# Gated cross-attention with a top-2 expert layer: routing taken into the attention, in one program instead of three stages

### What does this kernel compute?

```
x   = x + tanh(g_xattn) * ((softmax(q k^T) v) Wo)      # q from layernorm(x), k and v from ctx; 16 heads of 128
hs  = layernorm(x)                                     # 4 x 512 tokens of 512
p   = softmax(hs @ router.T)                           # 8 experts
s, e = top_k(p, 2);  s = s / sum(s)
for each of the 2 x 2048 (token, expert) pairs, sorted by expert:
    gate, up = columns 0::2 and 1::2 of (hs[token] @ gate_up[e])   # 512 -> 2 x 256
    row      = (up * silu(gate)) @ down[e]                         # 256 -> 512
    out[token] += row * s
x   = x + tanh(g_ffn) * out
```

### Which lines change?

Attention, routing and the expert tiles are now one program block. The rows of batches 0 to 2 are routed in slots 7 to 11 of the next batch: a table `ROUTING` adds to those slots the load of the batch's rows, its layernorm, transposes, logits, picks, ranks and masks. Each batch's picks are ranked against running counts, and a slot is now known by expert and place, so that the token of each place is added up over the batches; the last batch is routed after the last slot, from the accumulator in SBUF. The expert weights are loaded in units of two pieces into memory of their own that lies over buffers of attention, and are loaded during and behind the last slots; all splits are made after attention. The transposes on VectorE that prepare the next batch ("flip") move from slots 9 to 14 to slots 5, 6 and 12 to 14.

```diff
-def route(...): ...          # a block of its own, 16 tiles
-def expert_tiles(...): ...   # a block of its own
+        ROUTING = {
+            7: [(("k", 0), [("h_stats", (0, 1))]), (("q", 0), [("h_stats", (2, 3))]), (("v", 2), [("h_aggr", 0)])],
+            8: [(("q", 0), [("h_std", 0)]), (("v", 2), [("h_rstd", 0), ("h_rows", (0, 1))])],
+            9: [(("k", 0), [("h_rows", (2, 3))]), (("t", 0), [("h_store", 0)]),
+                (("v", 0), [("h_turn", 0)]), (("pv", 0), [("logits", 0)]),
+                (("pv", 1), [("h_turn", 1)]), (("pv", 2), [("logits", 1)]),
+                (("pv", 3), [("h_turn", 2)]), (("q", 0), [("logits", 2)]),
+                (("pv", 4), [("h_turn", 3)]), (("pv", 6), [("logits", 3)])],
+            10: [(("norm", 0), [("counts", 0)]), (("k", 0), [("convert", 0), ("pick_first", 0)]),
+                 (("q", 0), [("pick_second", 0)]), (("wqk", 0), [("second_exp", 0)]), (("v", 2), [("gains", 0)]),
+                 (("pv", 6), [("ranks", 0)]), (("v", 3), [("ranks_read", 0)])],
+            11: [(("k", 0), [("place", 0)]),
+                 (("q", 0), [("mark", 0), ("mark", 1), ("mark", 2)]), (("pv", 4), [("add_mark", 0), ("add_mark", 1), ("add_mark", 2)]),
+                 (("v", 2), [("mark", 3), ("mark", 4), ("mark", 5)]), (("pv", 6), [("add_mark", 3), ("add_mark", 4), ("add_mark", 5)]),
+                 (("ot", 0), [("mark", 6), ("mark", 7)]), (("v", 3), [("add_mark", 6), ("add_mark", 7), ("fold", 0)])]}
...
+            def turn_rows(c, t, rows, bank):
+                pe.wait_ge(h_ready, QT * c + t + 1)
+                for k in range(KT):
+                    ins = pe.transpose(bank[:, k * P:(k + 1) * P], rows[:, t, k * P:(k + 1) * P], ident[:])
+                ins.then_inc(hT_done, 1)
+
+            def logits_of(c, t, turned_rows, out):
+                pe.wait_ge(hT_ready, QT * c + t + 1)
+                for k in range(KT):
+                    ins = pe.matmul(out, turned_rows[:, k * P:(k + 1) * P], rT[:, k], start=k == 0, stop=k == KT - 1)
+                ins.then_inc(logits_done, 1)
+            def ranks(c):      # 8 products
+            def add_mark(c, i):  # 1 product
...
+            # sync: loads of the expert weights
+                if n == N - 1:
+                    sp.wait_ge(proj_done, units_before(N - 1))
+                    load_experts(0, 2)
+                load_wo(n)
+                if n == N - 1:
+                    load_experts(2, 3)
...
+            load_experts(3, 5)      # after the last scores
+            sp.wait_ge(turned, ST)
+            sp.wait_ge(pv_done, ST * N)
+            load_experts(5, 8)
...
+            # gpsimd, after attention
+            make_counts(B - 1)
+            for u in range(WEIGHT_UNITS):          # 24
+                if u not in UNITS_OF_DVE:          # 15 to 23
+                    w_low(u)
+            tiles["gpsimd"](pool, slots_ready, experts_listed)
...
+            # scalar, after attention
+            h_std(B - 1)
+            act.wait_ge(out_bank_free, 1 + QT * N)
+            nc.scalar.dma_start(x2_v[B - 1], acc[:]).then_inc(acc_moved, 16)
+            act.wait_ge(counts_ready, B)
+            for u in range(0, 4):
+                w_high(u)
+            for t in range(QT):
+                act.wait_ge(hT_done, QT * (B - 1) + t + 1)
+                high(last_hT[:, t], turn_banks[t], hT_ready)
+            act.wait_ge(h_ready, QT * B)
+            nc.scalar.dma_start(h_v[B - 1], last_h[:]).then_inc(last_h_stored, 16)
+            for u in range(4, 12):
+                w_high(u)
+            second_exp(B - 1)
+            for u in range(12, WEIGHT_UNITS):
+                w_high(u)
+            tiles["scalar"](act)
...
+            # vector, after attention
+            h_aggr(c)
+            convert(c)
+            h_rstd(c)
+            for t in range(QT):
+                h_row(c, last_h, acc, t)
...
+            dve.wait_ge(acc_moved, 16 * 2 * B)
+            pick_first(c, ps_oT[:, 0:QT * E].rearrange("p (t e) -> p t e", t=QT))
+            pick_second(c)
+            gains(c)
+            read_ranks(c)
+            place(c)
+            for i in range(MARKS):      # 8
+                mark(c, i)
+            map_tiles(d)
+            fold(c)
+            list_slots(d)
+            list_experts(d)
+            for u in UNITS_OF_DVE:
+                w_low(u)
+            tiles["vector"](dve)
...
+            # tensor, ahead of the first expert tile
+            pe.wait_ge(weights_low_pool, WEIGHT_UNITS - len(UNITS_OF_DVE))
+            pe.wait_ge(weights_low_dve, len(UNITS_OF_DVE))
+            pe.wait_ge(experts_listed, 2)
+            tiles["tensor"](pe)
```

More of the change, by code:

```diff
@@ L54, in attention @@
     MOVED = 16 * NB * NB
+    E = router.shape[0]
+    F = gate_up.shape[2] // 2
+    FT = F // P
+    KW = KT + FT
+    T = B * SQ
+    CHOICES = 2
+    TILES = CHOICES * T // P + E - 1
+    MARKS = CHOICES * QT
+    MARK_RING = 4
+    RANGE = 2 * T
+    UNIT = 2
+    WEIGHT_UNITS = E * KW // UNIT
+    UNITS_OF_DVE = (15, 16, 17, 18, 19, 20, 21, 22, 23)
+    NEVER = -3.0e38
+    ROUND = 1.5 * 2 ** 23
+    FIRST_ROUTED = 7
     assert SQ == 512 and HALF == 512 and D == 512 and QT == 4 and KT == 4 and H % GROUP == 0 and ST == 8
+    assert F == 256 and E * T == P * P and KW % UNIT == 0 and KT % UNIT == 0
     x_v = x.rearrange("b (t p) d -> b p t d", p=P)
@@ L80, in sem @@
             return stack.enter_context(nc.semaphore(name))
+        acc = sb("acc", [P, QT, D])
         ident = sb("ident", [P, P])
[L83 to L89, removed]
+        columns = sb("columns", [P, 6])
+        gate, tanh_gate, eps, ffn_gate, tanh_ffn, spare = (columns[:, i:i + 1] for i in range(6))
         ln_stats = sb("ln_stats", [P, QT, 6])
@@ new lines, in flamingo_block @@
+        stage_flat = stage[:].rearrange("p f t d -> p (f t d)")
+        wv_flat = wv_raw[:].rearrange("p k d -> p (k d)")
+        moved_flat = moved[:].rearrange("p a t k j -> p (a t k j)")
+        last_probs = stage_flat[:, 0:QT * SK].rearrange("p (t k) -> p t k", t=QT)
+        xn = stage[:, 2]
+        with ExitStack() as shared:
+            last_hT = over("last_hT", [P, QT, D])
+            last_h = over("last_h", [P, QT, D])
+            last_counts = over("last_counts", [P, D])
+        with ExitStack() as shared:
+            below_raw = over("below_raw", [P, SHARED])
+            w_raw = []
+            for e in range(E):
+                over(f"below_w_raw{e}", [P, KW, D])
+                w_raw.append(over(f"w_raw{e}", [P, KW, D]))
@@ new lines, in flamingo_block, with slices @@
+        tile_rows = sb("tile_rows", [P, 4 * D])
+        e_hT = halves("e_hT", [P, D])
+        y = sb("e_y", [P, 2, D])
+        actT = halves("e_actT", [P, F])
+        weights = sb("weights", [P, E, 2, KW, D], F32R)
+        def slices(flat, **sizes):
+            views, at = {}, 0
+            for name, size in sizes.items():
+                views[name] = flat[:, at:at + size]
+                at += size
+            return views
+        COUNTS = P + QT
+        TABLE_COUNTS = TILES + E + E * E
@@ new lines, in desk @@
+        def desk(consts, whole, temps, last):
+            view = slices(consts, earlier=P, ones=P, count=P, token=QT)
+            view["counts"] = consts[:, 2 * P:2 * P + COUNTS + (TABLE_COUNTS if last else 0)]
+            view["whole"] = whole
+            marks = MARK_RING * P
+            sizes = dict(mark=QT * E, chosen=CHOICES * QT * E, picked=QT * E, place_of=QT * E, marked=CHOICES * QT * E,
+                         gains=QT * E, top=QT, second=QT, second_exp=QT, gain=CHOICES * QT, place=CHOICES * QT,
+                         tile=CHOICES * QT, row=CHOICES * QT, in_tile=marks, in_row=marks)
+            if last:
+                view.update(slices(consts[:, 2 * P + COUNTS:], minus_p=TILES, begins=E, lower=E * E))
+                sizes.update(of_experts=E, begin=1, tile_of=TILES, end=E, lowest=E * E, ended=TILES * E,
+                             expert=TILES, edge=TILES, slot_pad=TILES)
+            view.update(slices(temps, **sizes))
+            for name in ("mark", "picked", "place_of", "gains"):
+                view[name] = view[name].rearrange("p (t e) -> p t e", t=QT)
+            for name in ("chosen", "marked"):
+                view[name] = view[name].rearrange("p (c t e) -> p c t e", c=CHOICES, t=QT)
+            for name in ("in_tile", "in_row"):
+                view[name] = view[name].rearrange("p (m j) -> p m j", m=MARK_RING)
+            return view
@@ L174, in attention @@
         out_bank_free = sem("out_bank_free")
+        start_counts = sem("start_counts")
+        start_copied = sem("start_copied")
+        router_loaded = sem("router_loaded")
+        rT_done = sem("rT_done")
+        rT_ready = sem("rT_ready")
+        hx_loaded = sem("hx_loaded")
+        h_stats_ready = sem("h_stats_ready")
+        h_mv_ready = sem("h_mv_ready")
+        h_std_ready = sem("h_std_ready")
+        h_rstd_ready = sem("h_rstd_ready")
```

(235 more changed lines are left out.)

965 lines of the change are left out of this document (395 added, 570 removed).

### What did one profiled run look like?

One profiled execution on the slowest core, in us unless ns is written; L12 is line 12 of the kernel. 1 busy time (PEld: TensorE's weight loads), 2 busy tenths in 40 slices (PEclk: granted clock), 3 DMA queues, 4 the chain that ended last, 5 costly groups with the idle time before them and its releaser, 6 DMA issues. The chain is left out here.

```text
span 2162.9 us, 29477 instructions
## 1 busy us (share of the span) xinstructions
PE 2063.7 (95%) x10526; PEld 1746.3 (81%) x10526; DVE 1461.7 (68%) x2118; ACT 1097.6 (51%) x1993; POOL 814.1 (38%) x562
## 2 busy tenths in 40 slices
PE   7999999999999999999999999999999996748998
PEld 6888888888888888888888888888888885736776
DVE  5777677777767777877767777676667775682332
ACT  4555555565655555655555556555555553522333
POOL 1333333453333333533333335333333331153554
PEclk9999999999999999999999999999999999558999
DMA  4656555446555544466655554454444443733554
GB/s 134 148 123 146 127 123 126 117 117 165 126 144 122 121 118 119 104 159 146 146 123 127 127 122 117 110 146 111 111 112 111 111 98 91 263 99 79 98 98 77
DMA packets 248592, 268.31 MB, mean 124 GB/s; under 512 B 101560, under 2 KB 183480, under 8 KB 248448
## 3 DMA queue, kind: packets, MB, share of 16 engines
q1 hardware_dynamic: 238416, 243.45, 46.0%
q0 software_dynamic: 9888, 22.98, 5.1%
q10 hardware_dynamic: 144, 0.00, 0.0%
HBM read 114.21 MB, written 21.82 MB: 63 GB/s over the span
## 5 line engine op out<-in xcount | busy, mean ns | idle before, releaser
L410 POOL TENSOR_TENSOR pT_lo<-moved,pT_hi 128x512 fp32r<-128x512 f32 x252 | 327.7, 1312 | 647.6 <-ACT pT_hi L445 608.5
L481 ACT ACTIVATE probs<-ps_scores,neg_max 128x1024 f32<-128x1024 f32 x252 | 281.4, 1117 | 136.2 <-DVE neg_max L569 115.1
L569 DVE TENSOR_REDUCE neg_max<-ps_scores 128x1 f32<-128x1024 f32 x256 | 313.5, 1225 | 35.8 <-PE ps_scores L23 24.6
L576 DVE STREAM_TRANSPOSE blocks<-probs 128x1024 f32<-128x1024 f32 x252 | 311.3, 1235 | 0.0
L21 PE MATMUL ps_proj<-wvp_hi,ctxT_hi 128*128 128x256 f32 x1024 | 290.3, 283 | 8.3 <-DVE kT_second_lo L544 7.3
L445 ACT ACTIVATE pT_hi<-moved 128x512 fp32r<-128x512 f32 x504 | 277.0, 624 | 38.6 <-DMA moved<-blocks 35.3
L23 PE MATMUL ps_proj<-wvp_hi,ctxT_lo 128*128 128x256 f32 x1024 | 289.9, 283 | 0.0
L22 PE MATMUL ps_proj<-wvp_lo,ctxT_hi 128*128 128x256 f32 x1024 | 289.9, 283 | 0.0
L544 DVE TENSOR_TENSOR v_lo<-ps_proj,v_hi 128x256 fp32r<-128x256 f32 x256 | 106.1, 415 | 175.3 <-ACT v_hi L445 174.4
L21 PEld LDWEIGHTS ps_proj<-wvp_hi,ctxT_hi 128*128 128x128 f32 x1024 | 195.7, 191 | 18.9 <-DVE kT_second_lo L544 7.0
L21 PE MATMUL ps_oT<-pT_hi,v_hi 128*128 128x512 f32 x512 | 202.0, 394 | 2.7 <-DVE pT_lo L544 2.5
(11 more groups left out here) (220 smaller groups left out, 4396.4 us busy)
## 6 DMA issues: line engine op xcount, KB each, us to landing
moved<-blocks SPq DMA_DIRECT2D x1008, 128.0 KB, 2.4
wqk_raw<-in_L_xattn_Wk_dram SPq DMA_DIRECT2D x64, 256.0 KB, 3.4
wqk_raw<-in_L_xattn_Wq_dram SPq DMA_DIRECT2D x64, 256.0 KB, 3.1
wv_raw<-in_L_xattn_Wv_dram SPq DMA_DIRECT2D x32, 512.0 KB, 5.0
wo_raw<-in_L_xattn_Wo_dram SPq DMA_DIRECT2D x64, 256.0 KB, 2.6
w_raw<-_ffn_expert_gate_up_dram SPq DMA_DIRECT2D x32, 256.0 KB, 3.2
stage<-in_ctx_dram SPq DMA_DIRECT2D x96, 64.0 KB, 2.5
stage<-in_x_dram SPq DMA_DIRECT2D x4, 1024.0 KB, 6.0
```

The source lines that it names most:

```text
L410: nc.gpsimd.tensor_tensor(out, whole, high.bitcast(F32), ALU.subtract).then_inc(ready, 1)
L481: nc.scalar.activation(probs[:, i % 2] if n < N - 1 else last_probs[:, i], ps_scores[i % 2][:], ACT.Exp, bias=neg_max[:, ring, i:i + 1], a ...
L569: nc.vector.tensor_reduce(neg_max[:, ring, i:i + 1], ps_scores[i % 2][:], AX_X, ALU.max, negate=True).then_inc(max_ready, 1)
L576: nc.vector.transpose(blocks[:, :, i].rearrange("p c k j -> p k c j"), probs[:, i % 2].rearrange("p (k c j) -> p k c j", c=NB, j=BLK)).the ...
```

### What were the times without the change?

| | |
|---|---|
| time, median of 3 | 2165.11 us (2162.17 to 2165.26) |
| profiled execution | 2164.66 us, span 2162.9 us |
| granted TensorE clock, mean | 0.97 |
| TensorE busy | 2063.7 us, 95% |
| VectorE busy | 1461.7 us, 68% |
| ScalarE busy | 1097.6 us, 51% |
| GpSimd busy | 814.1 us, 38% |

### What was predicted before the run?

TensorE was taken to bound attention, and VectorE's last-batch routing chain the stretch behind it. From 2165 us, 74 saved behind attention and 42 paid for three routed batches gave 2133 us, range 2112 to 2152.

### What happened to the run time?

New time over old: 0.9923, so faster.

| | before | after |
|---|---|---|
| time, median | 2163.64 us (2161.06 to 2165.26, 4 runs) | 2146.73 us (2145.30 to 2148.08, 4 runs) |
| ratio | | 0.9923 (0.9906 to 0.9940) |
| profiled execution, span | 2164.66 us, 2162.9 us | 2145.69 us, 2143.6 us |
| last addition into the accumulator ends | 1826.9 us | 1870.1 us |
| first product of an expert tile starts | 1953.7 us | 1934.2 us |

The kernel is 17 us faster, 0.8%. The two traces split the span's 19.3 us into three terms: attention ends 43.2 us later, the stretch between attention and the first expert product falls from 126.8 to 64.0 us, that is by 62.8, and the 39 tiles take what they took.

The account below looks back on a forecast made before the run.

Parts of the forecast that it names:

- 74 us saved behind attention: Between the last addition and the first expert product, 53 us were to stand where 126.8 stood.
- 42 paid inside it: In attention's slots, three routed batches were to cost 14 us each: 10 of TensorE work, 4 of waits.
- TensorE sets the pace inside attention: In attention TensorE is busy for a slot's whole 27.5 us, so routing work put on it lengthens the slots.
- 10 us a batch of TensorE work and 4 of waits: Per routed batch: transposes and logit products 5.7 us, rank and mask products about 4; waits for copies and VectorE 4.
- The 27.5 us that I called a slot: Attention slot length taken from the profile before, with TensorE busy for all of it and VectorE for 19.
- the six hand-overs of the logits through one bank: In routed slots, named as the main place where TensorE waits for copies, within 4 us of waits a batch.
- VectorE has the room for its part: In attention's slots VectorE is busy for 19 of 27.5 us and has 8 us to spare in each.
- My way to slower: In routed slots, 16 mask operations take 1.26 us beside GpSimd, not 0.28; a batch costs 28 us or more: about 2176.
- The sum had no gain from the early loads of expert weights: The sum 2165 - 74 + 42 contained no term for loading expert weights during the last slots.
- VectorE ends 49 us behind attention, the first product comes at 53: Behind attention VectorE's chain was to end last, at 49 us; the first tile's gather, transposes and split add 4.
- the rest of my 49: VectorE's last-batch layernorm, picks, masks and lists, a wait on ScalarE, then nine units in about 11 us.
- A wait of VectorE for ScalarE's exponential: Behind attention, VectorE waits on ScalarE's exponential, which stands behind 12 units of high halves; no separate size given.

### Why was the prediction right, and where a step failed?

The forecast was 2133 us, between 2112 and 2152, as a sum of two terms: 74 us saved behind attention and 42 paid inside it. Measured were 2146.7 us, 62.8 saved and 43.2 paid. The main cause of the outcome is this trade. Behind attention TensorE mostly waited, and with three of four batches no longer routed there, and no change of program block, the stretch from the last addition to the first expert product fell from 126.8 to 64.0 us; no run tells how much of it each of the two is worth. In the slots of attention that took the routing TensorE had no idle time, so that routing's own matrix work made nine slots longer, by 41.1 us together. Two thirds of what was saved was given back.

- **TensorE sets the pace inside attention, so routing's matrix work is paid in full: right.** I had 10 us a batch of TensorE work and 4 of waits. The profile has 11.1 and 2.6: slot 9 of a routed batch (a slot is the work of one head) took 36.2 us for 27.8, slots 10 and 11 took 29.7 and 31.3. (The 27.5 us that I called a slot were the windows I had cut.) The two errors nearly cancel. The waits also came elsewhere than I had put them, above all at the six hand-overs of the logits through one bank: there only one cost something, 0.5 us, and 1.4 were a wait for VectorE's addition of the output. Of the 43.2 us paid 41.1 are these slots; 1.5 more are in the last full slot, where the granted clock was at half for 3.4 us; nothing in my sum stood for that, and that it came so near to 43.2 is in part luck. With the logit products of three batches issued twice, 3.6 us more on TensorE a batch, slot 9 grew by another 2.9 to 3.1 us, so that waits absorb about a fifth. How far that carries to the total is less clear: three slots gave 8.9 us, the median rose by 4.1.
- **VectorE has the room for its part: right.** It was busy for 26.2 and 26.9 us in the two slots with picks and masks; TensorE had no idle time in the first and waited 0.6 us in the second. My way to slower, mask operations held up by GpSimd until a batch costs 28 us, did not come: of the 16 in each of the three batches one took 2.25 us, one 1.32 and 14 took 0.27 to 0.34, with GpSimd busy for 11.2 of that slot's 31.3 us.
- **The sum had no gain from the early loads of expert weights: right, they bring none.** With all eight experts loaded only after attention the kernel took 2144.4 us and had 64.4 us behind the last addition as against 64.0; the 12.6 MB were in 16 us before VectorE's chain of routing ended.
- **VectorE ends 49 us behind attention, the first product comes at 53: this step failed.** VectorE ended at 60.5 us, and the first product came at 64.0. The estimate had no term for what GpSimd's 15 splits, which run beside VectorE's chain of small operations for 36 us, do to that chain. Ten of the operations took 2.05 to 2.4 us instead of 0.16 to 0.23. With GpSimd held back until the chain was over they took 0.16 to 0.23, and the list of experts stood 33.6 us behind the last addition instead of 50.1; with GpSimd's splits left out, and copies by ScalarE in their place, the first product came at 50.6 us and the kernel took 2128.6 us. In that run VectorE ended 44 us behind attention, so that the rest of my 49 was some 5 us too high and hid a part of the miss. A wait of VectorE for ScalarE's exponential, which the estimate had, was hidden by the slow operations, and showed, with 3.5 us, only when GpSimd was held back. I had the effect in a row of before, a mask operation of 1.26 us, and spent it on the slots, where it hardly matters, and not on the stretch where GpSimd never pauses.

On that effect the Trainium skill, "SBUF — State Buffer", section "Who interferes with whom", says that a VectorE instruction with two SBUF inputs, or in a mode with two ports, and a GpSimd instruction that reads SBUF exclude each other for a whole instruction, while a reduction never contends. The traces agree: eight operations with two SBUF tiles, and two with one tile and scalars, took 2.05 to 2.4 us, beside GpSimd splits of 2.3 to 2.4 us, and the reductions between them took 0.19. One operation of one tile with scalars took only 0.24; it had started 0.2 us before the end of a split.

### What carries over to other kernels?

Work moved out of an idle stretch into a saturated one is paid again there: count the instructions that it puts on the engine that sets the pace, at that engine's time per instruction, and take the difference. Where a chain of small dependent operations on VectorE runs beside large two-input operations on GpSimd, price most of its links, reductions aside, at one whole operation of the other engine (here 2.05 to 2.4 us); it is the chain's length in links, not its work, that counts. Setting the large operations behind the chain is no cure by itself: here it freed 16.5 us in the chain and made the kernel 16.6 us slower, 2163.3 for 2146.7 us, as the splits then had to be waited for. The gain of 18 us came only where GpSimd's splits were left out and ScalarE, which had time, wrote in their place, and no run did the full work that way. When such a chain ends last, moving transfers ahead of it brings nothing.

### What did the runs show of the hardware that was not expected?

- A VectorE operation of 4 elements a partition took 2.39 us beside GpSimd's 128x1024 splits and 0.17 without them, fourteen times as long, and in a chain of such operations nearly every one with SBUF operands alone, reductions and the reciprocal aside, paid it.
- Both sides are slower when both have large operations: nine splits of 128x1024 on VectorE took 10.3 us alone and 27.5 beside GpSimd's, GpSimd's fifteen 35.2 us beside small operations and 43.4 beside large ones.
- A logit product with 8 moving columns took 0.25 us on TensorE in float32 and at full clock (16 of them 4.0 us), where the products of halves with 512 columns follow each other every 0.23 us in the same slot: here a small float32 product costs as much as a large product of halves. The Trainium skill, "TensorE: Matmul & The Clock Gate", section "LDWEIGHTS (loading the stationary operand)", says that a weight load's time goes by the columns of the stationary operand; these had 128 each, and two passes, but no run here changed them.
- The core's transfers reached about 400 GB/s in all and kept near it (330 to 411) for some 30 us, with the weights loaded behind attention.
- The granted clock of TensorE fell to half for 3.4 us in the last full slot of the kernel after, and not in the same slot of the run with GpSimd held back, although TensorE had waited 2.5 us in both; the slot was 1.5 us longer with it.
